# Twelve of sixteen token tiles go through the sorted experts instead of eight, and the scatters follow the choice at once

**Profiler page.** The page is one execution under the profiler, slowest core; times in us unless marked ns, Lnnn a source line. Parts: engine busy times, 40 slices in busy tenths (PEclk is TensorE's granted clock), DMA queues, the critical chain, the costliest instruction groups (busy, mean ns, idle before and its releaser), DMA issues. The chain is left out here.

```text
span 1448.9 us, 22686 instructions
## 1 busy us (share of the span) xinstructions
PE 1357.5 (94%) x8397; PEld 645.2 (45%) x8397; DVE 1179.9 (81%) x2145; ACT 1063.4 (73%) x1202; POOL 1040.3 (72%) x532
## 2 busy tenths in 40 slices
PE   6899999999999999999999999999999759979893
PEld 3433444444444444444444444444445435546673
DVE  6778888888888888888888888888888668875653
ACT  5777888788888888888878888888877446446563
POOL 2954898989898989899898989898750005449232
PEclk9999999999999999999999999999999969999997
DMA  1030303031222223031303132222203200000201
GB/s 42 1 73 16 81 15 74 15 74 33 56 44 51 45 45 70 19 75 21 74 15 73 23 66 45 51 45 44 73 16 117 45 11 2 1 15 29 66 20 48
DMA packets 38813, 62.65 MB, mean 43 GB/s; under 512 B 14100, under 2 KB 22561, under 8 KB 35120
## 3 DMA queue, kind: packets, MB, share of 16 engines
q0 software_dynamic: 5504, 31.49, 10.3%
q1 hardware_dynamic: 33200, 29.72, 8.5%
HBM read 26.55 MB, written 6.20 MB: 23 GB/s over the span
## 5 line engine op out<-in xcount | busy, mean ns | idle before, releaser
L793 DVE TENSOR_TENSOR probs<-score_pv_ps,shift 128x512 f32<-128x512 f32 x1024 | 665.1, 686 | 145.8 <-PE score_pv_ps L640 145.6
L748 ACT ACTIVATE probs<-probs,cb_all 128x1024 f32<-128x1024 f32 x512 | 585.5, 1146 | 153.2 <-DVE probs L793 150.5
L638 PE MATMUL score_pv_ps<-q_hi,kc_hi 128*128 128x512 f16 x1024 | 389.5, 380 | 1.7 <-DVE probs L793 0.9
L639 PE MATMUL score_pv_ps<-q_lo,kc_hi 128*128 128x512 f16 x1024 | 388.1, 379 | 0.0
L640 PE MATMUL score_pv_ps<-q_hi,kc_lo 128*128 128x512 f16 x1024 | 388.1, 379 | 0.0
L776 DVE CUSTOM_DVE_ANT_0 dif_abs<-max_ps,dif_abs 128x1024 f32<-128x1024 f32 x248 | 301.2, 1215 | 0.2 <-ACT dif_abs L711 0.2
L711 ACT ACTIVATE dif_abs<-max_ps 128x1024 f32<-128x1024 f32 x248 | 251.6, 1015 | 61.0 <-PE max_ps L596 57.0
L531 POOL TENSOR_TENSOR wdT_lo<-probs,wdT_hi 128x2048 f16<-128x2048 f32 x58 | 238.0, 4104 | 68.5 <-ACT wdT_hi L723 66.0
L531 POOL TENSOR_TENSOR wuT_lo<-probs,wuT_hi 128x2048 f16<-128x2048 f32 x57 | 233.9, 4103 | 4.8
L638 PEld LDWEIGHTS score_pv_ps<-q_hi,kc_hi 128*128 128x128 f16 x1024 | 99.6, 97 | 175.1 <-issue 45.8
L640 PEld LDWEIGHTS score_pv_ps<-q_hi,kc_lo 128*128 128x128 f16 x1024 | 100.2, 98 | 120.9
(11 more groups left out here) (285 smaller groups left out, 1701.2 us busy)
## 6 DMA issues: line engine op xcount, KB each, us to landing
kc_scratch<-kc_scratch POOLq DMA_DIRECT2D x28, 1024.0 KB, 7.2
shift<-shift_rows SPq DMA_DIRECT2D x60, 256.0 KB, 3.6
kc_scratch<-L_ffn_W_down SPq DMA_DIRECT2D x2, 1024.0 KB, 5.4
sorted_rows<-fill SPq DMA_DIRECT2D x1, 1950.0 KB, 12.4
xs<-sorted_rows SPq DMA_DIRECT2D x7, 260.0 KB, 5.0
x<-L_attn_query SPq DMA_DIRECT2D x4, 256.0 KB, 3.7
out<-x SPq DMA_DIRECT2D x4, 256.0 KB, 2.4
y_late<-token_rows SPq DMA_DIRECT2D x2, 512.0 KB, 4.4
```

The source lines that it names most:

```text
L638: nc.tensor.matmul(dst, kc_hi[:, h % 3, ks], q_hi[:, qs], start=True, stop=False)
L639: nc.tensor.matmul(dst, kc_hi[:, h % 3, ks], q_lo[:, qs], start=False, stop=False)
L748: nc.scalar.activation(two, two, ACT.Exp, bias=cb_all[:, 0, h:h + 1], scale=1.0 / SQD).then_inc(exp_done, 1)
L793: nc.vector.tensor_tensor(probs[:, (h * NT + kt) % PRING, c, :], score_bank(h, s), shift[:, par, c, :], ALU.add).then_inc(sub_done, 1)
```

**Starting point.**

| what | before |
|---|---|
| time, median of 3 | 1450.19 us (1449.91 to 1450.3) |
| profiled execution: its time, its span | 1450.66 us, 1448.9 us |
| TensorE busy | 1357.5 us, 94% |
| VectorE busy | 1179.9 us, 81% |
| ScalarE busy | 1063.4 us, 73% |
| GpSimd busy | 1040.3 us, 72% |
| loads of the sorted rows | 7, of 260 KB, 5.0 us from issue to landing |

**Reference program.**

```python
B, T, D = x.shape                      # 1, 2048, 128
xf = x.reshape(B * T, D)
logits = xf @ gate_W.T                 # 8 experts
pi = _sinkhorn(-logits)                # 20 rounds of row and column normalisation over all tokens
_, top_idx = jax.lax.top_k(pi, TOP_K)  # TOP_K = 2
g = jnp.einsum('nd,efd->enf', xf, W_gate)              # F = 512
u = jnp.einsum('nd,efd->enf', xf, W_up)
y = jnp.einsum('enf,edf->end', jax.nn.silu(g) * u, W_down)
n_ar = jnp.arange(xf.shape[0])
out = jnp.zeros_like(xf)
for k in range(TOP_K):
    out = out + y[top_idx[:, k], n_ar] * pi[:, k:k + 1]
return out.reshape(B, T, D)
...
x = x + _layernorm(_L0_ffn_ref(_layernorm(x, axis=-1), ...), axis=-1)
```

**Change tried.** The number of dense tiles goes from 8 to 4 (one chunk), that of sorted tiles from 8 to 12. So the sorted path has 24 scatters, 19 slots and 38 units in place of 16, 15 and 30. The second choice of experts stands one piece earlier; the counting of places stands in chunk 0, after piece 26 on VectorE and after piece 28 on TensorE. One scatter follows each of GpSimd's pieces from 26 on, and the other 18 follow the last piece. All weighing of chunk 0's outputs, its statistics and its normalisation come after its last piece. The sums of the last stage go to a tile that is in use no more, and the counting's PSUM bank is another.

```diff
 SUMS_BEHIND = [PIECES[SINK_FROM + i * SINK_HALVES // 2] for i in range(SINK_ITERS - 1)]
-CHOOSE_AT = (24, 26)
+CHOOSE_AT, PLACES_AT = (24, 25), 26
 LATE = 6
-LATE_AT = {27: (0,), 28: (1,), 29: (2,), 30: (3, 4), 31: (5,)}
-STAT_AT, GUESS_AT, NORM_AT = 5, 7, 9
-DENSE = 2
-DT = 8
+DENSE = 1
+DT = 4
 ST = NT - DT
 SLOT = 2 * P
 NSLOT = (2 * ST * P + NX * (SLOT - 1)) // SLOT
...
-POS_AT = 1
-SCATTER_AT = [3 + i * 25 // (2 * ST) for i in range(2 * ST)]
...
-    fin, fst, fmean, fvar, frstd, fnewt, fshift = (sb("f" + n, [P, ST] + w) for n, w in (
-        ("in", [E]), ("st", [6]), ("mean", []), ("var", []), ("rstd", []), ("newt", []), ("shift", [])))
+    fin = h2[:, 0:ST, :]
+    fst, fmean, fvar, frstd, fnewt, fshift = (sb("f" + n, [P, ST] + w) for n, w in (
+        ("st", [6]), ("mean", []), ("var", []), ("rstd", []), ("newt", []), ("shift", [])))
...
-    position_ps = bank[4][:, 0:2 * ST * NX]
+    position_ps = bank[5][:, 0:2 * ST * NX]
...
-            for c in range(DENSE - 1):
-                store(c)
             sp.wait_ge(scattered, 16 * 2 * ST)
...
-            for c in range(1, DENSE):
-                for n in range(HID):
-                    hidden_lo(c, n, False)
-                    if c == DENSE - 1:
-                        for i, at in enumerate(SCATTER_AT):
-                            if at == n:
-                                scatter_tokens(i)
+                if n >= PLACES_AT:
+                    scatter_tokens(n - PLACES_AT)
+            for i in range(HID - PLACES_AT, 2 * ST):
+                scatter_tokens(i)
...
-            for c in range(1, DENSE):
-                for n in range(HID):
-                    silu(c, n, False)
-                    hidden_hi(*((c, n - 1) if n else (c - 1, HID - 1)), False)
-                    if n == GUESS_AT:
-                        norm_guess(c - 1)
-            hidden_hi(DENSE - 1, HID - 1, False)
+            hidden_hi(0, HID - 1, False)
+            norm_guess(0)
...
-                if u == 5:
-                    norm_guess(DENSE - 1)
...
-            for c in range(1, DENSE):
-                for n in range(HID):
-                    hidden(c, n, False)
-                    e, j = divmod(n, FT)
-                    if j == 0 and e < 2:
-                        weigh(c - 1, NX - 2 + e, False)
-                    elif j == 0:
-                        weigh(c, e - 2, False)
-                    if n == POS_AT and c == DENSE - 1:
-                        positions()
-                    if n == STAT_AT:
-                        output_statistics(c - 1)
-                    if n == NORM_AT:
-                        normalise(c - 1)
-
...
+            for n in range(hidden_count[0], HID):
+                hidden(0, n, True)
+                if n in CHOOSE_AT:
+                    choose(CHOOSE_AT.index(n))
+                if n == PLACES_AT:
+                    positions()
+            for e in range(NX):
+                weigh(0, e, e < LATE)
+            output_statistics(0)
+            normalise(0)
...
-            weigh(DENSE - 1, NX - 2, False)
             low_columns(0)
             low_columns(1)
-            weigh(DENSE - 1, NX - 1, False)
             for u in range(UNITS):
                 unit_product(u)
                 if u:
                     unit_lo(u - 1)
                 if u % 4 == 0 and u and u // 4 + 1 < len(GROUPS):
                     low_columns(u // 4 + 1)
-                if u == 2:
-                    output_statistics(DENSE - 1)
-                if u == 8:
-                    normalise(DENSE - 1)
...
                     pe.wait_ge(y_late_ready, e)
+                elif not first and c == 0:
+                    pe.wait_ge(place_ready, 1)
                 elif not first:
                     pe.wait_ge(weigh_done, c * NX + e - 1)
...
-                pe.wait_ge(weigh_done, (DENSE - 1) * NX - 1)
...
-            for c in range(1, DENSE):
-                for n in range(HID):
-                    up(c, n, False)
-                    if c == DENSE - 1 and n == POS_AT:
-                        token_positions()
-                    if c == DENSE - 1 and n == 2 * FT - 1:
-                        pe.wait_ge(place_ready, 1)
-                    if n == FT - 1:
-                        down(c - 1, NX - 1, False)
-                    elif n % FT == FT - 1:
-                        down(c, n // FT - 1, False)
-
+            pe.wait_ge(h2_lo_ready, NC)
+            for n in range(HID):
+                up(0, n, True)
+                if n == 1:
+
+                    pe.wait_ge(ela_ready, 2)
+                    nc.tensor.matmul(sums_ps, onesf[:, :], ela[:, :, :], start=True, stop=True).then_inc(colsum_done, 1)
+                if n == PLACES_AT + 2:
+                    token_positions()
+                if n % FT == FT - 1 and n > FT:
+                    down(0, n // FT - 1, True)
...
+            down(0, NX - 1, False)
             transposes(0)
             transposes(1)
-            down(DENSE - 1, NX - 1, False)
```

More of the change, by code:

```diff
@@ L1289, in choose, with positions @@
                     nc.vector.tensor_tensor(both[:, :, :], hots[:, 0, NT - ST:NT, :], hots[:, 1, NT - ST:NT, :], ALU.add).then_inc(both_ready, 1)
+            def positions():
+                dve.wait_ge(tables_ready, 6)
+                dve.wait_ge(position_done, 1)
+                link(nc.vector.tensor_reduce(counts[:, :], position_ps[:, ST * NX:2 * ST * NX].rearrange("p (t e) -> p e t", e=NX), axis=AX.X, op=ALU.add))
+                link(nc.vector.tensor_tensor(grid[:, :, :], counts[:, :, None].broadcast_to([P, NX, NX]),
+                                             thresholds[:, None, :].broadcast_to([P, NX, NX]), ALU.is_gt))
+                link(nc.vector.tensor_reduce(tiles[:, :], grid[:, :, :], axis=AX.X, op=ALU.add))
+                link(nc.vector.tensor_tensor(grid[:, :, :], earlier[:, :, :], tiles[:, None, :].broadcast_to([P, NX, NX]), ALU.mult))
+                link(nc.vector.tensor_reduce(base[:, :], grid[:, :, :], axis=AX.X, op=ALU.add))
+                link(nc.vector.scalar_tensor_tensor(position[:, :, :], base[:, None, :].broadcast_to([P, ST, NX]), float(SLOT),
+                                                    position_ps[:, 0:ST * NX].rearrange("p (t e) -> p t e", e=NX), ALU.mult, ALU.add))
+                for k in range(2):
+                    link(nc.vector.tensor_tensor(both[:, :, :], hots[:, k, NT - ST:NT, :], position[:, :, :], ALU.mult))
+                    link(nc.vector.tensor_reduce(place[:, k, :], both[:, :, :], axis=AX.X, op=ALU.add))
+                nc.vector.tensor_copy(place_i[:, :, :], place[:, :, :]).then_inc(place_ready, 1)
+                link(nc.vector.tensor_tensor(slot_grid[:, :, :], slots[:, :, None].broadcast_to([P, NSLOT, NX]),
+                                             base[:, None, :].broadcast_to([P, NSLOT, NX]), ALU.is_ge))
+                link(nc.vector.tensor_reduce(slot_expert[:, :], slot_grid[:, :, 1:NX], axis=AX.X, op=ALU.add))
+                nc.vector.tensor_scalar(slot_weights[:, :], slot_expert[:, :], float(FT), None, ALU.mult).then_inc(slot_weights_ready, 1)
             def hidden(c, n, first):
@@ L1371, in _ @@
                     choose(CHOOSE_AT.index(n))
[L1372 to L1393, removed]
@@ L1552, in down, with token_positions @@
                         sums_behind(("down", e, t))
+            def token_positions():
+                cols = lambda a, b: slice(a * NX, b * NX)
+                pe.wait_ge(tables_ready, 6)
+                pe.wait_ge(both_ready, 1)
+                ranks, totals = position_ps[:, 0:ST * NX], position_ps[:, ST * NX:2 * ST * NX]
+                nc.tensor.matmul(ranks, tri[:, :], both[:, :, :], start=True, stop=False)
+                for d in range(1, ST):
+                    nc.tensor.matmul(ranks[:, cols(d, ST)], onesf[:, :], both[:, 0:ST - d, :], start=False, stop=(d == ST - 1))
+                nc.tensor.matmul(totals, onesf[:, :], both[:, :, :], start=True, stop=True).then_inc(position_done, 1)
             pe.wait_ge(h2_lo_ready, NC)
```

**Outcome.** Run time went down by 1.1%.

The changed kernel takes 1434.73 us (median of four runs, 1433.47 to 1435.6) against 1450.07 us for the kernel before beside it: a ratio of 0.9893, 95% interval 0.9876 to 0.9911. It is faster by 15.3 us. The profiled executions have spans of 1433.7 and 1448.9 us.

What follows compares the result with a forecast made beforehand. The prediction took the last scatter to bound the start of the sorted units. Its terms: 1450.2 - 38.8 + 20.4 + 4 - 4 + 2 = 1433.8 us, given as 1433 us, range 1425 to 1443 us.

Steps and rivals of the forecast that it cites:

- The units can't start until the last scatter has gone out: Start of the sorted units, kernel before: they wait for the last of 16 scatters at 1335.8 us; first activation 11.2 us later.
- The last scatter starts 38.8 us earlier: Scatters on GpSimd: 24 of 0.98 us, 0.15 us between them, six subtractions of about 1.2 us; last starts near 1297 us.
- The places are ready at 1265 us: Counting of places: choice over by about 1258.5 us, then a piece, a wait and 5.1 us of counting; places at about 1265.
- The rest of chunk 0 fits under the scatters: Dense chunk 0: its remaining work, weighing and normalisation fit under the scatters and subtractions; no time of their own was added.
- Eight units cost 20.4 us: Sorted units: eight are added; two take 5.09 us in the steady stretch, so the addition is 20.4 us.
- The last stage costs 4 us more: Last stage: it works on 12 tiles instead of 8, estimated at 4 us more.
- 4 us come back in the first thirty units: Between the units: the second chunk's last products, statistics and table loads no longer stand there; about 4 us come back.
- The low clock costs 2 us: TensorE before the units: idle for some 15 us, so a lower granted clock; 2 us were given for that.
- The strongest way to the other side: Scatters without work between them take 2 us each, not 1.13; units 20 us later, about 1454 us; chance of slower 0.09.

**Why the prediction was right, and which terms were off.**

The prediction was 1433 us, faster, with 1425 to 1443 us as the range; 1434.73 us was measured.

The main cause of the outcome: the second dense chunk, which TensorE had to finish before the sorted units, is gone, and eight units that take 20.3 us stand in its place; what the units now wait for is the last of 24 scatters, which starts at 1301.1 us, where the last of 16 started at 1335.8. In the kernel before, TensorE was busy without a gap from 1320 to 1350 us and the first unit's activation came at 1347.05; now it comes at 1311.82. Two runs show that the removed chunk carries the gain and not the earlier start of the scatters. With 12 sorted tiles and the old order of choice, weighing and counting the kernel still had a ratio of 0.9902 to the kernel before, against 0.9893 and 0.988 for the change as a whole in two other groups of runs. With the second chunk kept and the scatters issued early, so that the last one started 23.5 us sooner, it was slower, 1.0055, and the first unit came 8.8 us later, of which 7.3 us are longer waits of TensorE. The early counting is worth 3.3 us, counted from the start of the choice of experts to the end in one profiled execution of each kernel; the ratios don't resolve it.

- *The units can't start until the last scatter has gone out.* Right for the kernel after: six more scatters moved the last scatter and the first unit by 7.5 us each. For the kernel before the sentence held only half. Its scatters were spread over the dense chunk and ended near its end; the chunk itself was the bound, and with the scatters issued two after a piece instead, the last one 23.5 us earlier, nothing was won. The prediction reckoned the gain from the scatters' times alone, and that came out because the chunk went as well.
- *The last scatter starts 38.8 us earlier.* It was 34.7 us, counted from the start of the span, 4.1 us less. This is the largest miss. The gap ahead of a scatter was put at 0.15 us, which is what it is behind a subtraction (0.15 to 0.18 us in the kernel before); two scatters in a row have 0.30 us between them, which makes 1.26 us each instead of 1.13 and, over 18 scatters, 2.4 us. The five steps with a subtraction took 12.0 us instead of 11.7. The first scatter started at 1266.4 instead of the assumed 1265, another 1.4 us. The 0.15 us are an error in reading: the price of a row of equal instructions was taken from a trace in which they never stood in a row. The prediction's own terms (1265, 23 times 1.13, six subtractions of 1.2) give 1298.2 and not its 1297; five subtractions stand between the scatters in the trace, and with five the 1297 is right.
- *The places are ready at 1265 us.* 1265.3 us, with luck. The counting began at 1258.94, right behind the choice, so the piece and the wait that were put ahead of it didn't come; but it took 6.4 us for 24 columns of places, where 5.1 us had been read off for 16.
- *The rest of chunk 0 fits under the scatters.* Right. VectorE and ScalarE are done before 1292 us, TensorE at about 1283, the units' rows arrive at 1306.
- *Eight units cost 20.4 us.* 20.3 us.
- *The last stage costs 4 us more.* 3.6 us. 1.4 us of it lie in the last four outputs of the units: from the last unit's activation to the last output 7.5 us pass instead of 6.1, at a granted clock of 0.77 in that stretch against 1.00 before. 0.7 us are the longer load of the result rows, 4.60 against 3.92 us. From the landing of that load to the end 13.4 us pass instead of 10.9: 2.5 us for the work on 12 tiles instead of 8. The way from the last output to the start of the load was 1.0 us shorter.
- *4 us come back in the first thirty units.* 3.9 us, from the first activation to the thirtieth. The trace of the kernel before shows where the second chunk stood in the way: VectorE's statistics between the fourth and the fifth activation (2.9 us apart, now 2.0), two table loads of 1.28 us between the sixth and the seventh (4.4 us apart, now 3.8), and VectorE's normalisation between the tenth and the eleventh (4.3 us apart, now 2.4). That makes 3.4 of the 3.9 us. The table loads gave back the least, since the clock fell at that place in the changed kernel.
- *The low clock costs 2 us.* Neither confirmed nor refuted for the whole time. TensorE's idle stretch was 23.6 us, not 15. With TensorE kept busy through it by added products, the first activation followed the last scatter 1.7 us sooner and the seventh 3.1 us sooner, and the end came 2.0 us sooner, counted from the start of the choice of experts in one profiled execution of each. The medians moved by 0.2 us, and the runs don't resolve that. The page "TensorE: Matmul & The Clock Gate" of the Trainium skill ("Wait — 56ns, not 53.3ns?") gives products that follow each other N / 1.2 GHz when the array is cold and N / 2.4 GHz plus 2.5 ns when it is warm. The trace agrees: products of 256 columns start 0.21 us apart at a granted clock of 0.50 and 0.11 us apart at 1.00.

In the sum the misses partly cancel. The scatters were put 4.1 us too favourably. Against that, 2 us were set down for the low clock between last scatter and first unit, and the distance fell by 0.5 us: before, TensorE had a last dense product of the second chunk to do between the transposes and the first unit, and the low clock took about what its removal gave (5.4 us from the first transpose to the first activation in both kernels). That these two offset each other is argued and no run separates them. The 0.5 us lie ahead of the transposes, which start 5.3 us behind the last scatter instead of 5.9. With 0.4 us less at the end, 4.1 - 2.5 - 0.4 gives 1.2 us, the difference between the predicted change of 16.4 us and the 15.2 us between the two spans. That the forecast came within 2 us of the time is therefore in part luck. It was given as 1433 us, while its terms add up to 1433.8.

The strongest way to the other side was that scatters in a row queue up at 2 us each. It did not come: they were issued 1.26 us apart and landed 2.3 us (median) after their issue, as in the kernel before.

**What to carry to other kernels.**

When work is moved from an engine's own queue to a later stage, look for what that stage waits for once the old bound is gone: here 24 scatters issued by GpSimd in 35 us. TensorE has no work through the last 18 us of them and for 5 us more, until the rows are there. Take the price of an instruction issued in a row from a row of them, and where the trace has none, add the engine's issue between two. Before you advance side work on an engine, see whose input that engine makes in between: with two scatters for each piece instead of one for every one or two pieces, TensorE waited 10.1 us more for GpSimd and 7.3 us more in all.

**What the runs showed of the hardware.**

A scatter of 128 rows of 520 bytes holds GpSimd for 0.96 us, with 0.30 us before the next one, while the median time to the landing is 2.3 us whether they follow each other directly or with a subtraction between them. So the issue and not the transfer set the pace: the DMA share was 0.16 in that stretch. The page "DMA: Bandwidth & Descriptors" of the Trainium skill ("Anatomy of one DMA — SWDGE (gpsimd) path") puts the fixed time of one such transfer at about 2.0 us, most of it the receipt of the write, and calls the generation of descriptors small. The 2.3 us to the landing agree with the first; as to the second, an indirect scatter took 0.96 us of GpSimd and 1.26 us from one to the next, which was not small here, and the measurement decides. What GpSimd does in this time the trace doesn't show.

With 96 added products, 20.9 us without a break, and then 2.65 us without products, the clock was at 0.50 in the first unit. With products through the gap up to the transposes and between them it stayed at 1.00. And the clock fell a second time while the units were already running: in the changed kernel the seventh activation stood 3.8 us behind the sixth, at a granted clock of 0.50 from 1323.3 to 1326 us. In the runs with the old order and with six more scatters that distance was 2.6 us, and the clock was 1.00 there.

```profile
1323.30:1326.00 2.70, 2.70 (x15) 1.97 (x14) 0.78 (x2) 0.95 (x3) 1.50 (x2) 0.50 0.11 30
```

```profile
1328.00:1332.00 4.00, 3.94 (x43) 3.18 (x41) 2.57 (x4) 2.02 (x5) 1.99 (x2) 1.00 0.08 20
```

The first line is the kernel after, the second the one with the old order at the same units. Ahead of both TensorE had waited 2.0 us for ScalarE. This is where 1.3 us of those two runs' later start came back, so in them the later first unit did not show one for one at the end. What makes the second fall come or not was not tried.

The Sinkhorn rounds took 0.8 us longer in the kernels with 12 sorted tiles (51.3 us from the first to the last column sum in the six traces with 12, 50.5 us in the two with 8). None of the runs isolates that, and it stays open.
